# The seam between layer 2's attention and its expert phase: a copy on another engine, an earlier weight load, fewer idle turnings, and late loads spread over a loop

### What does this kernel compute?

```python
x = x + tanh(g_xattn[1]) * L1_xattn(layernorm(x), ctx)      # per sequence of 112 rows
xf = layernorm(x).reshape(3584, 256)
shared = silu(xf @ Ws_up) @ Ws_down
aff = xf @ centroids.T                                      # 64 experts
_, idx = top_k(aff + expert_biases, 8)
w = sigmoid(take_along_axis(aff, idx)); w = w / (sum(w) + 1e-8)
h = silu(einsum('td,edf->etf', xf, W_up)); y = einsum('etf,efd->etd', h, W_down)
x = x + tanh(g_ffn[1]) * (shared + sum over the 8 chosen of w * y)
```

### Which lines change?

At the end of layer 2, ScalarE and no longer GpSimd copies the last sequence's rows; VectorE makes the eight picks (`pick`, `place_end`) before the counts of tiles and no longer after them; the second group of up weights is issued before the store of sequence 30 and no longer after it; TensorE runs 24 idle turnings and no longer 70. In the expert phase, SyncE's loads are written out without a hardware loop: one of the 14 late tiles is loaded after each sixteenth tile, and one of the seven loads of `x3` after every second sixteen, where before all `x3` loads lay among the first 16 tiles and all late loads between tiles 16 and 17.

```diff
@@ SyncE, end of layer 2
                 sp.wait_ge(scored, H * (NB - 1))
                 experts_up(0)
-                store(NB - 2)
                 sp.wait_ge(scored, H * NB)
                 experts_up(1)
+                store(NB - 2)
                 sp.wait_ge(turned, H * NB)
                 experts_up(2)
@@ TensorE
                 pe.wait_ge(weighted, NB)
-                for _ in range(70):
+                for _ in range(24):
                     pe.transpose(bank[0][:, :P], ident[:], ident[:])
@@ ScalarE
                 for i in range(NB):
                     body(i, i % 2, i == 0, i == NB - 1)
+                act.wait_ge(y_normed, NB)
+                wait_kept(act, NB - 1, H)
+                act.wait_ge(lane_full["dve"], uses.out(NB - 1, "va3"))
+                nc.scalar.copy(rows_last[:, :, 0:D], x1ln[:].unsqueeze(1).to_broadcast([NQ, TOP_K, D])).then_inc(kept_rows, 1)
                 uses.run(hooks, NB, None, 0, last=True)
@@ VectorE
                 post("rank")
+                pick(p, range(TOP_K))
+                dve.wait_ge(counted, 1)
+                place_end(p)
                 tile_counts()
-                pick(p, range(TOP_K))
-                place_end(p)
                 tile_table()
@@ GpSimd
-                wait_kept(pool, p, H)
-                pool.wait_ge(lane_full["dve"], uses.out(p, "va3"))
-                pool.wait_ge(y_normed, p + 1)
-                nc.gpsimd.tensor_copy(rows_last[:, :, 0:D], x1ln[:].unsqueeze(1).to_broadcast([NQ, TOP_K, D])).then_inc(kept_rows, 1)
+                pool.wait_ge(kept_rows, p + 1)
                 nc.gpsimd.tensor_scalar(rows_last[:, :, D], rows[:, :, D], float(NQ * TOP_K), None, ALU.add).then_inc(renumbered, 1)
                 pool.wait_ge(renumbered, p)
-                pool.wait_ge(kept_rows, p + 1)
@@ SyncE, expert phase (TURN = 16, N = 288, LATE = 274, OWN // GROUP = 7)
-                for b in range(TURN):
-                    load(b, b)
-                    g = b - (TURN - OWN // GROUP)
-                    if g >= 0:
-                        sp.dma_start(x3[:, g, :RUN], x3_rows[:, g]).then_inc(x3_here, 16)
-                for n in range(LATE, N):
+                def load_late(n):
                     row = from_table(mybir.EngineType.SP, n, 1, E * CAP)
                     sp.dma_start(xr_late[n - LATE], rows_d[bass.ds(row, P), :]).then_inc(late_in[n - LATE], 16)
-                with nc.sync.Fori(1, N // TURN - 1) as m:
-                    for b in range(TURN):
-                        load(m * TURN + b, b)
-                for n in range(N - TURN, LATE):
+
+                for n in range(LATE):
                     load(n, n % TURN)
+                    if n % TURN == TURN - 1:
+                        g = n // TURN
+                        if g < N - LATE:
+                            load_late(LATE + g)
+                        if g % 2 == 0 and g // 2 < OWN // GROUP:
+                            sp.dma_start(x3[:, g // 2, :RUN], x3_rows[:, g // 2]).then_inc(x3_here, 16)
```

### What did one profiled run look like?

The page is one execution under the profiler, slowest core; times in us unless marked ns, Lnnn a source line. Parts: engine busy times, 40 slices in busy tenths (PEclk is TensorE's granted clock), DMA queues, the critical chain, the costliest instruction groups (busy, mean ns, idle before and its releaser), DMA issues. The chain is left out here.

```text
span 2499.3 us, 63654 instructions
## 1 busy us (share of the span) xinstructions
PE 2393.9 (96%) x19932; PEld 1810.2 (72%) x19933; DVE 1609.4 (64%) x5036; ACT 1580.9 (63%) x4813; POOL 731.3 (29%) x871
## 2 busy tenths in 40 slices
PE   7999999999998999999999999999999968999996
PEld 5778778778776566666666667666676657888885
DVE  4777777777774466676676766666676653433338
ACT  2777777777774566566566566566566526777770
POOL 2000000000000013223233233233233245777771
PEclk8999999999999999999999999999999979999999
DMA  5111111111111311111111111111111157666679
GB/s 159 41 42 47 49 37 50 47 37 50 46 36 62 109 31 42 37 41 43 36 42 43 36 43 43 35 43 43 34 44 43 53 159 244 196 194 193 193 262 380
DMA packets 145290, 210.09 MB, mean 84 GB/s; under 512 B 23976, under 2 KB 108506, under 8 KB 145026
## 3 DMA queue, kind: packets, MB, share of 16 engines
q1 hardware_dynamic: 114322, 139.92, 19.0%
q0 software_dynamic: 26544, 60.21, 7.2%
q10 hardware_dynamic: 4160, 6.55, 0.7%
HBM read 118.21 MB, written 96.75 MB: 86 GB/s over the span
## 5 line engine op out<-in xcount | busy, mean ns | idle before, releaser
L1456 ACT ACTIVATE wup<-bank,nmax 112x375 f32<-112x375 f32 x512 | 296.7, 585 | 110.2 <-DVE nmax L1560 109.1
L767 ACT ACTIVATE prob<-bank,nmax 112x375 f32<-112x375 f32 x512 | 291.4, 578 | 66.1 <-DVE nmax L845 62.1
L845 DVE TENSOR_REDUCE nmax<-bank 112x1 f32<-112x375 f32 x512 | 254.9, 540 | 69.8 <-PE bank L589 69.8
L1904 POOL DMA_INDIRECT expert_rows<-rows,ids x248 | 237.3, 957 | 155.0 <-ACT wup L1456 108.0
L1560 DVE TENSOR_REDUCE nmax<-bank 112x1 f32<-112x375 f32 x512 | 255.4, 540 | 21.5 <-PE bank L1252 21.2
L1315 PE MATMUL bank<-wup,wk 128*128 128x375 f32 x512 | 219.9, 512 | 2.2 <-DMA wup<-context_turned 1.0
L1021 POOL TENSOR_TENSOR stats<-stats,neg_half 112x1 f32<-112x1 f32 x64 | 35.1, 548 | 619.7 <-DVE stats L875 615.7
L1462 ACT COPY pT<-bank 128x336 f32<-128x336 f32 x512 | 201.4, 451 | 18.5 <-PE bank L1259 18.2
L1871 POOL TENSOR_TENSOR stats<-stats,neg_half 112x1 f32<-112x1 f32 x64 | 35.6, 557 | 565.1 <-DVE stats L1591 562.8
L596 PE MATMUL bank<-ident,prob 112*128 112x112 f32 x1536 | 197.2, 263 | 2.6 <-ACT prob L767 1.5
L2124 PE MATMUL bank<-wdn,wo 128*128 x576 | 188.3, 409 | 11.6 <-ACT wo L2214 8.5
(11 more groups left out here) (284 smaller groups left out, 5288.9 us busy)
## 6 DMA issues: line engine op xcount, KB each, us to landing
xr<-expert_rows SPq DMA_DIRECT2D x274, 129.0 KB
wup<-expert_results SPq DMA_DIRECT2D x14, 1024.0 KB, 17.8
wdn<-expert_results SPq DMA_DIRECT2D x14, 1024.0 KB, 20.6
wdn<-in_L_ffn_W_down_dram SPq DMA_DIRECT2D x8, 1024.0 KB, 12.2
expert_rows<-nowhere SPq DMA_DIRECT2D x56, 129.0 KB, 2.9
x_and_h_in<-stage SPq DMA_DIRECT2D x32, 224.0 KB, 2.4
xt<-x_and_h_in SPq DMA_DIRECT2D x32, 224.0 KB, 2.8
context_turned<-ctxT SPq DMA_DIRECT2D x32, 187.5 KB, 2.2
```

Source lines behind the costliest of these rows:

```text
L767: nc.scalar.activation(prob[:, n % RING, :NK], s_bank[r][:NQ, :NK], ACT.Exp, bias=nmax[:, r:r + 1], accum_out=rsum[:, par, h:h + 1]).then_ ...
L845: nc.vector.tensor_reduce(nmax[:, r:r + 1], s_bank[r][:NQ, :NK], AX, ALU.max, negate=True).then_inc(maxed, 1)
L1456: nc.scalar.activation(prob[:, n % RING, :NK], s_bank[r][:NQ, :NK], ACT.Exp, bias=nmax[:, r:r + 1], accum_out=rsum[:, par, n:n + 1]).then_ ...
L1904: nc.gpsimd.indirect_dma_start(rows_d, bass.IndirectOffsetOnAxis(ap=ids[:, k:k + 1], axis=0), rows[:, k, :], None).then_inc(scattered, 16)
```

### How long did it take before?

| what | before |
|---|---|
| median of 3 runs | 2498.98 us (2498.07 to 2500.73) |
| the profiled execution's own time | 2501.41 us |
| its span in the trace | 2499.3 us |
| PE busy | 2393.9 us (96%) |
| DVE busy | 1609.4 us (64%) |
| ACT busy | 1580.9 us (63%) |
| POOL busy | 731.3 us (29%) |
| DMA | 210.09 MB, mean 84 GB/s |

### What did the forecast say?

TensorE's idle turnings were taken to close layer 2, and late loads to hold up the ring in the expert phase, where TensorE is 97% busy. 9 + 10 = 19 us, less one for the clock: 2481 us, range 2474 to 2490.

### Faster or slower?

Faster: a run takes 0.75% less time than it did.

The changed kernel takes 2478.82 us (median of 4 runs, 2478.36 to 2482.16) against 2498.53 us before; the ratio is 0.9925, with a 95% interval of 0.9911 to 0.994. By the medians that is 19.7 us less, by the ratio 18.7, with an interval of about 15 to 22.

What follows compares the result with a forecast made beforehand.

Steps and rivals of the forecast that it cites:

- 9 us at the end of layer 2: End of layer 2: 6.6 us from 46 fewer idle turnings plus some 2.4 us from their earlier start, if scatters are done.
- 10 us in the expert phase: Expert phase, late loads spread: four missing scatters 5 us and the gap 8 us, counted as 10 us.
- a colder clock: Whole kernel: one microsecond taken off the 19 us gain for a colder clock.
- the turnings: TensorE, end of layer 2: 46 fewer idle turnings at 0.143 us each take 6.6 us away.
- the copy: End of layer 2: copy moved to ScalarE cuts a 2.55 us VectorE operation to about 0.2, moving later work some 2.4 us.
- the start of the pipeline: Start of the expert phase: part of the 5 us for four missing scatters, so 10 us were counted.
- The loads fit into the loop: Expert phase: spread out, the late loads fit beside a DMA share of 0.66.
- if the scatters are done by then: End of layer 2: GpSimd's 4.84 us wait shrinks or goes with earlier weights and picks; last scatter lands before TensorE is through.
- The feared slower end: Expert phase: TensorE enters at lower clock, written-out loads delay the ring a few us per sixteen tiles: 2506 us; slower 0.02.

### Why was the prediction right?

Forecast were 2481 us, 18 us less, from 9 us at the end of layer 2 and 10 us in the expert phase less one for a colder clock. Measured were 2478.8 us, 19.7 us less. The mechanism held in the expert phase; at the end of layer 2 it held for the turnings and the copy and failed for the scatters. Each term was mis-sized, the first 2.3 us too high, the second 4.0 too low and the microsecond for the clock 0.9 too high; that the forecast still came within 2 us is in part luck.

**The main cause is that the loads of the last 14 tiles (the late ones, with buffers of their own) and those of `x3`, which is needed only for the sum at the end, no longer crowd the first tiles of the expert phase.** Before, SyncE issued seven loads of `x3`, 512 KB each, among the first 16 tiles and then 14 late loads in a row before it came to the next tile of the ring, the DMA engines moved 342 GB/s, and GpSimd, which scatters one result for each tile, then stood still for 8.50 us. With the loads spread, the first 17 result scatters take 20.49 us and not 34.15, and from the first scatter to the reading back of the results 332.77 us pass and not 346.75: 14.0 of the 20.9 us that the profiled execution gains from the output projection of sequence 30 on, a point ahead of every edit's effect. With the spreading alone, the kernel took 2489.2 us against 2499.0, and in its trace that last stretch was 12.4 us shorter than before; with the end of layer 2 changed alone, it took 2494.6 us and the wait was still 7.49 us. The prediction allowed 10 us, since it put three of the 13 us that it counted (5 for four missing scatters, 8 for the gap) down to the start of the pipeline. That was the mis-sized term: after the change the scatters run 1.28 us apart from the first on, so the start costs nothing, and the whole stall was the loads'. How much of it the `x3` loads made and how much the late ones was not run apart, but the trace of the kernel before divides it: TensorE waited 3.41 us in all for the rows of the eleventh to the fourteenth tile, which were issued between the `x3` loads, and 7.52 us for the seventeenth, which was issued at 2087.70, behind the late ones. The other 2.7 us of the 13.7 are most likely the lower clock: before, TensorE was granted 0.59 in 2078 to 2082 and 0.51 in 2090.7 to 2095, after those waits; with the loads spread it was granted 1.00 all through the first 40 us. So in the expert phase the clock probably gave time back, where the prediction took a microsecond off for it.

**The loads fit into the loop, as forecast.** The DMA share of the steady stretch rose from 0.66 to 0.71, and the pace stayed at 40 scatters in 50 us. SyncE's loop written out did no harm: in the changed kernel no result scatter behind the first waits more than 0.31 us, in all 288. GpSimd, at 1.28 us for each, sets the pace of the whole expert phase there, and not TensorE, whose busy share in the steady stretch fell from 97% to 93% at the same pace.

**The end of layer 2 gave 6.7 us and not 9.** The expert phase starts 57.98 us after the output projection of sequence 30 and not 64.70. In terms of TensorE: the idle turnings, transposes that nobody reads, begin 2.44 us sooner, as forecast (2.4); they take 4.61 us where 70 took 10.03, so 5.42 us were saved and not 6.6; and TensorE then waits 1.57 us and not 0.43 for the block to end, which takes 1.14 us back: 2.44 + 5.42 - 1.14 = 6.72. The 46 turnings were priced at the mean of 70, 0.143 us each. Before, the clock was at its lower level, 1.2 GHz (0.50), until 2050 and granted 0.96 from there to 2056, at 2.4 GHz for most of it, so the last turnings were the cheap ones, and those were cut; the 24 that are left cost 0.192 each, at a granted clock of 0.60.

**The condition "if the scatters are done by then" failed.** The prediction said that GpSimd's standstill of 4.84 us before its last two scatters came from the up weights filling the DMA engines, and that it would shrink or go. It was wrong for the kernel before already: the weights' last packets had landed by 2040.7, 3 us before that standstill began at 2043.75, and the DMA share during it was 0.17. After the change it became 5.37 us, with no weight left to load: the last of SyncE's weight packets had landed before 2031, the DMA share from 2036 to 2050 was 0.19, and the sixth scatter had landed 1.5 us after its issue ended. So GpSimd's scatters, and no longer TensorE, close the block. That is also why the edits are needed together: with 24 turnings alone the expert phase starts 3.0 us sooner, with the early weights as well 4.3 us, and only with the copy on ScalarE and the picks first, which let the eight scatters start sooner (40.99 us after the projection and not 43.56), some 7 us.

**The copy and VectorE.** With GpSimd's copy gone, the VectorE operation beside it took 0.29 us instead of 2.55; before, it ended 0.06 us after that copy. With 24 turnings and early weights alone, the copy still on GpSimd, that operation came earlier and took 0.20 us, but one behind it was held for 2.38 us, until 0.08 us after the copy. The changed kernel keeps GpSimd's copy for the sequence before the last, and there a VectorE operation of 112x8 elements still takes 1.86 us beside it. The Trainium skill, "SBUF — State Buffer", section "Who interferes with whom", says that VectorE in a two-port mode and GpSimd exclude each other for a whole instruction; the trace agrees on the exclusion, in that the 1.90 us copy held the operation to its end. It does not show which mode the operation ran in, and as the record of the held operation starts 0.59 us before the copy's, it does not show which was issued first.

**The feared slower end did not come.** Feared was that TensorE enters the expert phase at the lower clock and the written-out loads delay the ring. In the trace of the changed kernel the 20 turnings that open the expert phase ran at a granted clock of 1.00. With the end of layer 2 changed alone, where TensorE waited 2.18 us before them, they took 4.04 us and not 2.38, at 0.59; yet the first scatter came 8.25 us after their start, and 8.16 in the changed kernel: the first rows are awaited anyway, so a cold start costs 0.1 us there.

**What stays open.** What holds GpSimd for 5 us before the seventh of eight scatters is not found. It stayed at its place when eight scatters were added earlier (6.30 us), when the last store was moved behind it (5.35 us), and when the table's DMAs were moved behind it as well (3.64 us, in one trace, so the table may account for some 1.7). In the changed kernel VectorE works only 2.2 us of it, so VectorE does not hold GpSimd all that time either.

### What carries over to other kernels?

Loads that are needed only at the end of a loop do not belong in front of it on the queue that feeds the loop: one or two for each sixteen tiles cost nothing here, bunched at the start they cost 13.7 us. Before a filler such as an idle turning is cut, look for what will end the wait next; here it was GpSimd's scatters, which let only 3.0 us through until other edits brought them forward. A copy on GpSimd is paid for by VectorE too: look for short VectorE operations with long times beside it, and expect the hold to pass to another operation when only their timing shifts.

### What did the runs show of the hardware that was not expected?

- GpSimd issued six scatters 1.25 us apart and then stood still for 3.6 to 6.8 us before the seventh, in all ten traces, with nothing in the program for it to wait for; in the changed kernel the sixth had landed 1.5 us into it. In the expert phase of the changed kernel, 288 follow one another 1.28 us apart without such a halt.
- Idle turnings are not of one price: 24 of them took 3.50 us in one run (granted clock 0.79 over that stretch) and 4.61 us in another (0.60). Both began at the lower level, 0.50; the clock rose near 2046.9, 1.5 us after they began, in the one and near 2045.7, 3.7 us after, in the other.
- TensorE's clock fell in one run before the last sequence's projection, which then took 5.58 us instead of 3.71; together with the products before it that is 3 us in one trace.
